# Second half's attention scores: a head's keys split between the upper and the lower 64 rows of the array

**Profile.** How to read it: one execution, slowest core, us unless ns; L and a number is a source line. 1 busy time by engine, 2 the same in 40 slices (tenths; PEclk the granted TensorE clock), 3 DMA queues, 4 the chain that set the end, 5 groups by cost and what they waited for, 6 DMA issues and landing times.

```text
span 3114.5 us, 42272 instructions; the slowest of 8 cores (3101.7 to 3114.5 us)
## 1 busy us (share of the span) xinstructions
PE 2996.7 (96%) x15766; PEld 1388.8 (45%) x15766; DVE 1136.0 (36%) x1715; ACT 1087.7 (35%) x1623; POOL 170.7 (5%) x236
## 2 busy tenths in 40 slices
PE   4999878999999999999999999999999999999997
PEld 3546433444444444444444444444444444444443
DVE  6355455555444444444333225331111111111123
ACT  4255545666555555555434203121001001000102
POOL 1222310000000000000000001100000000000002
PEclk9999889999999999999999999999999999999998
DMA  8864974766767766766665555644344344344352
GB/s 280 255 152 105 224 177 149 176 180 170 183 183 178 184 174 179 186 169 173 187 232 203 179 177 176 221 150 166 146 152 162 139 158 159 140 161 152 145 209 95
DMA packets 295833, 543.91 MB, mean 175 GB/s; under 512 B 222640, under 2 KB 223792, under 8 KB 246480
## 3 DMA queue, kind: packets, MB, share of 16 engines
q1 hardware_dynamic: 283008, 506.46, 53.7%
q0 software_dynamic: 12624, 34.75, 3.5%
HBM read 456.59 MB, written 32.11 MB: 157 GB/s over the span
## 4 chain that ended last, share of the span: by engine, by line
PE 90%; DMA 3%; DVE 3%; issue 2%; ACT 2%; SPq 0%; DVEq 0%; POOLq 0%; ACTq 0%
PE pf L1441 57%; PE pf L1420 13%; PE pf L1464 7%; PE ps_b L1345 2%; PE pr L1271 2%; PE pf L1217 1%; DMA stage<-aw 1%; PE po_b L1368 1%; DMA ptc<-pc 1%; PE pr L1315 1%; PE pr L1306 1%; PE pg L1262 1%; PE pr L1290 1%; DVE att L760 0%; PE pr L1217 0%
## 5 line engine op out<-in xcount | busy, mean ns | idle before, releaser
L1441 PE MATMUL pf<-hsl,ring 128*128 128x512 bf16 x4096 | 895.3, 379 | 0.0
L1441 PE MATMUL pf<-csl,ring 128*128 128x512 bf16 x4096 | 891.8, 379 | 0.0
L695 DVE CAST ring<-stage 128x2048 bf16<-128x2048 f32 x352 | 422.7, 1221 | 946.1 <-PE pf L1441 816.5
L1441 PEld LDWEIGHTS pf<-csl,ring 128*128 128x128 bf16 x4096 | 397.1, 98 | 487.1 <-issue 14.1
L1441 PEld LDWEIGHTS pf<-hsl,ring 128*128 128x128 bf16 x4096 | 395.6, 98 | 490.3 <-issue 22.1
L1420 PE MATMUL pf<-x2T,ring 128*128 128x512 bf16 x2048 | 452.4, 382 | 6.4 <-DVE hsl L850 6.4
L1420 PEld LDWEIGHTS pf<-x2T,ring 128*128 128x128 bf16 x2048 | 200.0, 98 | 244.5 <-issue 13.6
L1087 ACT ACTIVATE hsl<-pf,scales 128x512 bf16<-128x512 f32 x128 | 88.2, 689 | 462.7 <-PE pf L1441 462.0
L1087 ACT ACT_TABLE_LOAD x116 | 148.8, 1283 | 278.0 <-PE pf L1441 278.0
L1087 ACT ACTIVATE csl<-pf,scales 128x512 bf16<-128x512 f32 x128 | 88.2, 689 | 391.2 <-PE pf L1441 390.4
L1464 PE MATMUL pf<-ring,hsl 128*128 128x512 bf16 x1024 | 221.3, 379 | 0.0
(11 more groups left out here) (147 smaller groups left out, 1748.3 us busy)
## 6 DMA issues: line engine op xcount, KB each, us to landing
stage<-fw SPq DMA_DIRECT2D x352, 1024.0 KB, 5.8
stage<-aw SPq DMA_DIRECT2D x32, 1024.0 KB, 7.4
lx<-x_kv SPq DMA_DIRECT2D x33, 512.0 KB, 7.7
xresa<-x_own SPq DMA_DIRECT2D x8, 512.0 KB, 7.2
xp_d<-xresa POOLq DMA_DIRECT2D x8, 512.0 KB, 4.5
xresb<-x_own SPq DMA_DIRECT2D x8, 512.0 KB, 6.6
xp_d<-xresb POOLq DMA_DIRECT2D x8, 512.0 KB, 4.3
xra<-xp_d SPq DMA_DIRECT2D x8, 512.0 KB, 8.0
```

Of the source, the lines that this page charges most:

```text
L695: v.tensor_copy(dst, stage[STAGE_OF[p]][:, :]).then_inc(s_cast, 1)
L1441: ins = t.matmul(pf[2 * (m % 2) + th][:, :], cut(wt, k, 128), src[:, k * 1024 + th * 512:k * 1024 + th * 512 + 512], start=(k == 0), stop= ...
```

**Timings so far.**

| what | value |
|---|---|
| time, median of 3 runs | 3116.51 us (3111.93 to 3121.01) |
| profiled execution: its time, its span | 3116.0 us, 3114.5 us |
| TensorE (PE) busy | 2996.7 us, 96% |
| VectorE (DVE), ScalarE (ACT) busy | 36%, 35% |
| middle stage, 770 to 1020 us: PE busy, DMA busy, granted TensorE clock | 250.0 of 250 us, 0.72, 1.00 (2.4 GHz) |
| PE busy in the score matmuls (L1345), 520 to 1520 us | 80.3 us |
| chain that ended last: PE in all, L1345 | 90%, 2% |

**Task.**

```python
kc = conv(x, Wconv, stride 3); k_tmp = concat([x[:, :1], kc])
q, k, v = x @ Wq.T, k_tmp @ Wk.T, k_tmp @ Wv.T          # 16 heads of 64
scores = einsum('bhqd,bhkd->bhqk', q, k) * HD ** -0.5 + mask * -1e9
o = einsum('bhqk,bhkd->bhqd', softmax(scores), v)
x = x + layernorm(o @ Wo.T + bo)
h = silu(w1(xn) * s1) * (w2(xn) * s2)                    # xn: layernorm of x, 1024 -> 4096
h = gelu(h1(h)); h = gelu(h2(h))                         # 4096 -> 4096, twice
x = x + layernorm(w3(h))                                 # 4096 -> 1024
```

**Patch.** A head's keys now lie in both halves of the partitions: columns 0 to 511 and 1024 on in partitions 0 to 63, columns 512 to 1023 in 64 to 127, and both heads of the pair stand beside each other along the columns. The queries are loaded twice, into both halves of the partitions, in two buffers of 512 queries each. A step's second piece reads partitions 64 to 127, the others 0 to 63. The output buffer of a pair of heads becomes two of 512 columns, stored one by one.

```diff
-        kb = [at(f"kb{i}", TOP + 2816 * i, TKP, BF16) for i in range(2)]
+        kb = [at(f"kb{i}", TOP + 3584 * i, 2 * 896, BF16) for i in range(2)]
...
-        oT = [at(f"oT{i}", TOP + 29440 + 2048 * i, 1024, BF16) for i in range(2)]
+        oT = [at(f"oT{i}", TOP + 30976 + 1024 * i, 512, BF16) for i in range(2)]
...
-            def load_kvq(hp):
+            def load_kv(hp):
...
-                sy.dma_start(kb[k][:, :], k_d[hp]).then_inc(s_kvq[k], 16)
-                sy.dma_start(vb[k][:, :], v_d[hp]).then_inc(s_kvq[k], 16)
-                sy.dma_start(qb[k][:, :], q_d[hp, :, 1024:2048]).then_inc(s_kvq[k], 16)
+                heads = k_d[hp].rearrange("(h p) c -> p h c", h=2)
+                mine = kb[k][:, :].rearrange("p (h c) -> p h c", h=2)
+                sy.dma_start(mine[0:64, :, 0:512], heads[:, :, 0:512]).then_inc(s_kv[k], 16)
+                sy.dma_start(mine[64:128, :, 0:512], heads[:, :, 512:1024]).then_inc(s_kv[k], 16)
+                sy.dma_start(mine[0:64, :, 512:896], heads[:, :, 1024:TKP]).then_inc(s_kv[k], 16)
+                sy.dma_start(vb[k][:, :], v_d[hp]).then_inc(s_kv[k], 16)
+
+            def load_q(n):
+                hp, part = divmod(n, 2)
+                if n >= 2:
+                    sy.wait_ge(s_s, 8 * (n - 1))
+                heads = q_d[hp, :, 1024 + 512 * part:1536 + 512 * part].rearrange("(h p) c -> p h c", h=2)
+                for rows in (0, 64):
+                    sy.dma_start(qb[part][rows:rows + 64, :].rearrange("p (h c) -> p h c", h=2),
+                                 heads).then_inc(s_qb[part], 16)
...
-            load_kvq(0)
-            load_kvq(1)
+            load_kv(0)
+            load_q(0)
+            load_q(1)
+            load_kv(1)
...
                             transpose_b(hs - B0 - 1)
+                            if (hs - B0) % 8 == 1 and 1 <= (hs - B0) // 8 < 15:
+                                load_q((hs - B0) // 8 + 1)
...
-            for hp in range(8):
-                g.wait_ge(s_oev, 2 * (hp + 1))
-                g.dma_start(o_d[8:16, :, hp, :].rearrange("t p q -> p t q"),
-                            oT[hp % 2][:, :].rearrange("p (t q) -> p t q", t=8)).then_inc(s_ost[hp % 2], 16)
+            for n in range(16):
+                hp, half = divmod(n, 2)
+                g.wait_ge(s_oev, n + 1)
+                g.dma_start(o_d[8 + 4 * half:12 + 4 * half, :, hp, :].rearrange("t p q -> p t q"),
+                            oT[half][:, :].rearrange("p (t q) -> p t q", t=4)).then_inc(s_ost[half], 16)
...
                 if i % 16 == 0:
-                    t.wait_ge(s_kvq[k], 48 * (hp // 2 + 1))
+                    t.wait_ge(s_kv[k], 64 * (hp // 2 + 1))
+                if i % 8 == 0:
+                    t.wait_ge(s_qb[jj // 4], 32 * (hp + 1))
...
-                for c0 in range(0, w, 512):
+                for c0, rows, at0 in ((0, 0, 0), (512, 64, 0), (1024, 0, 512)):
                     c1 = min(w, c0 + 512)
-                    ins = t.matmul(ps_b[:, c0:c1], qb[k][hh * 64:hh * 64 + 64, jj * 128:(jj + 1) * 128],
-                                   kb[k][hh * 64:hh * 64 + 64, c0:c1], start=True, stop=not on_pe or c1 <= m0)
+                    if c0 < w:
+                        ins = t.matmul(ps_b[:, c0:c1],
+                                       qb[jj // 4][rows:rows + 64, hh * 512 + (jj % 4) * 128:hh * 512 + (jj % 4 + 1) * 128],
+                                       kb[k][rows:rows + 64, hh * 896 + at0:hh * 896 + at0 + c1 - c0],
+                                       start=True, stop=not on_pe or c1 <= m0)
```

More of the change, by code:

```diff
@@ L228, in build_core_program @@
         s_st = sems("kvq_out", 6)
-        s_kvqa, s_kvq = sems("kvqa_in", 3), sems("kvq_in", 2)
+        s_kvqa, s_kv, s_qb = sems("kvqa_in", 3), sems("kv_in", 2), sems("qb_in", 2)
         s_pta, s_ptb = sems("pta_in", 8), sems("ptb_in", 3)
@@ L290, in build_core_program @@
                 [at(f"ptc{i}", STAGE + 3072 * i, 1536, BF16) for i in range(4)]]
-        kb = [at(f"kb{i}", TOP + 2816 * i, TKP, BF16) for i in range(2)]
[L293 to L296, removed]
-        oT = [at(f"oT{i}", TOP + 29440 + 2048 * i, 1024, BF16) for i in range(2)]
+        kb = [at(f"kb{i}", TOP + 3584 * i, 2 * 896, BF16) for i in range(2)]
+        vb = [at(f"vb{i}", TOP + 7168 + 2816 * i, TKP, BF16) for i in range(2)]
+        qb = [at(f"qb{i}", TOP + 12800 + 2048 * i, 1024, BF16) for i in range(2)]
+        p_b = [at(f"pb{i}", TOP + 16896 + 2816 * i, TKP, BF16) for i in range(2)]
+        pt_b = [at(f"ptb{i}", TOP + 22528 + 2816 * i, TKP, BF16) for i in range(3)]
+        oT = [at(f"oT{i}", TOP + 30976 + 1024 * i, 512, BF16) for i in range(2)]
         woT = [at("woa", 12288, 8192, BF16), at("wob", TOP, 8192, BF16)]
@@ L462, in load_wo @@
                     for s in (s_osta, s_ost)[ch]:
-                        sy.wait_ge(s, 64)
+                        sy.wait_ge(s, (64, 128)[ch])
                     if ch == 0:
@@ L552, in sync_program @@
                         if hs % 16 == B0 + 4 and 1 <= hs // 16 < 7:
-                            load_kvq(hs // 16 + 1)
+                            load_kv(hs // 16 + 1)
                         if B0 < hs <= B0 + 128:
                             transpose_b(hs - B0 - 1)
+                            if (hs - B0) % 8 == 1 and 1 <= (hs - B0) // 8 < 15:
+                                load_q((hs - B0) // 8 + 1)
                         if hs == WO_AT - 4:
@@ L682, in cast @@
                         for s in s_ost:
-                            v.wait_ge(s, 64)
+                            v.wait_ge(s, 128)
                     dst = cut(woT[1], i, 2048)
@@ L1066, in o_out @@
                 a.wait_ge(s_pv, 8 * (n + 1))
-                if half == 0 and hp >= 2:
-                    a.wait_ge(s_ost[hp % 2], 16 * (hp // 2))
-                a.activation(cut(oT[hp % 2], half, 512), po_b[:, :], AF.Copy, bias=0.0, scale=1.0).then_inc(s_oev, 1)
+                if hp:
+                    a.wait_ge(s_ost[half], 16 * hp)
+                a.activation(oT[half][:, :], po_b[:, :], AF.Copy, bias=0.0, scale=1.0).then_inc(s_oev, 1)
             def gate_silu(ch, s):
```

**Effect.** The kernel now needs 0.67% less time.

The changed kernel takes 0.9933 of the time before (95% interval 0.9915 to 0.9952), which is 20.9 us of 3116.51 us (15.0 to 26.5). It took 3094.85, 3095.29 and 3098.98 us; two further executions, in which one die ran at a lower granted clock, count in the median of all five, 3098.98 us, and such executions are left out here and in all that follows.

A forecast was written before the change was run, and what follows sets the result against it. TensorE was taken to set the pace from 515 to 1540 us; 59,392 hidden columns make 24.7 us, nothing is added on TensorE, and 3116.5 less 24.5 gives 3092 us, expected between 3086 and 3104.

The forecast's parts named there:

- Score steps priced by the columns of their upper rows: Second half's score steps between feed-forward matmuls: pieces run side by side, the 1280 wide step falling from 0.65 to 0.43 us.
- the change of matmul kind: In each score step, switching to another kind of matmul was said to take about 0.11 us beyond the columns.
- Doubled queries and split keys not waited for: Extra transfers for score steps, issued some seven steps ahead, should cause no waits; no time was added for them.
- The rival: Score steps: softmax and transpose land late under extra small transfers, TensorE waits, time stays 3117 us; chance within 0.3%: 0.08.
- The whole of it reaching the end: Over 16 heads, 59,392 hidden columns or 24.7 us; 24.5 us taken off the kernel's 3116.5 us.

**Why the prediction was right.**

**The main cause.** The kernel got 20.9 us faster because the second piece of each score step now runs on the lower 64 rows of TensorE's array while the first runs on the upper 64, in a stretch where TensorE hardly waited: half a microsecond before, in some 1000 us. With every other part of the change kept and only the second piece put back on the upper rows, the stretch of the scores went back from 982.08 to 1003.41 us (1003.65 us before), and the whole kernel to 3124.3 us, no faster than before.

**Score steps priced by the columns of their upper rows: right.** The 1280 wide step was to fall from 0.65 to 0.43 us. It fell from 0.64 to 0.43 us, and all 128 steps from 72.9 to 47.9 us, 25.0 us where 24.7 us was forecast. Steps of 768, 896 and 1024 columns all take 0.32 us now, which is 512 columns at 2.4 GHz (0.21 us) and 0.11 us; this time beyond the columns stayed as it was. The prediction put it down to the change of matmul kind, which no run tested. In a 1408 wide step on core 5 the first two matmuls now start 3 ns apart (1000.632 and 1000.635 us); before, both on the same rows, they started 226 ns apart (1001.603 and 1001.829 us, a 1280 wide step). The Trainium skill, TensorEngine Tiling (Array Packing), section Tiling Modes, says that different tiles of the array can run weight loads and matmuls in parallel. For the matmuls this trace agrees. For the weight loads it decides nothing: before, two loads of a step, both on the same rows, already overlapped (starts 15 ns apart, 1001.599 and 1001.614 us, 0.09 us each).

**Doubled queries and split keys not waited for: right.** With those parts kept and the overlap alone taken away, the stretch was that of before to 0.3 us, so they cost nothing there. The rival, that the probabilities' transposes would come late under the extra small transfers, showed once on two of the eight cores: TensorE waited 1.6 us for one on the slowest core, and 0.3 us on another. It need not come from the extra transfers: one core of the kernel without them (old layout, shorter maximum) waited 2.2 us for transposes, and with them and the shorter maximum no core waited for one.

**The whole of it reaching the end: the term that was mis-sized.** The sum took 24.5 us (24.7 us of columns, rounded down without a reason given), as if TensorE set the pace in all 128 steps. In the first 30, which ride in the gate stage, a second chain was nearly as long: VectorE's maximum, a table load, the exponential, another table load, SiLU and the product, for which the next block of matmuls waits. In one step before, the product ended 0.12 us ahead of the mask matmul; that step's scores then got 0.22 us shorter and the chain did not, so TensorE waited. Over the 30 steps the time from the mask matmul (which adds the mask behind the scores) to the next block rose from 3.1 to 6.6 us, so that the stretch gained 21.6 us. Shortening that chain alone (maximum over 512 columns) took these 6.6 us to 2.4 us and the stretch to 977.95 us; the same edit on the kernel before took only 0.7 to 1.1 us off its stretch. The slack was to be read in the rows of before, from the end of each product to the block that waited for it; the total of PE's waits, half a microsecond, says that a chain does not bind, not how near it is to binding.

**What to carry to other kernels.**

Where matmuls contract over 64 rows and TensorE sets the pace, place pieces that write different banks on alternate halves of the array; price them by the columns of the busier half plus the time beyond the columns that a pair which already runs so shows. Then, before taking the whole sum, measure in each stage how long before its use the runner-up chain delivers: a saving per step beyond that slack turns into a wait. Read the result from the start of the stretch to its end on one core, for the whole kernel's scatter of some microseconds hides what a change in one stage does.

**What the runs showed that was not expected.**

The wait feeds itself in part. In the changed kernel the maximum of one step in the gate stage (core 1) began 0.83 us after the mask matmul (597.08 to 597.91 us), since VectorE was still at the products of the block before (596.58 and 1.41 us); the same step before the change had 0.46 us there (602.77 to 603.23 us). With the shorter maximum, where TensorE did not wait, it is 0.62 us (606.42 to 607.04 us, core 5). So about half of the delay comes with the shorter scores, which let the mask matmul start earlier than the products end, and the other half goes with the waits. The waits are mostly too short for the waits view, which lists 0.9 us of them on core 5: the mask matmul's record covers most of each, and only the distances between starts show the 3.5 us that came back.

The stretch repeats very closely: 977.95 us on all eight cores with the shorter maximum, while the whole span of these cores runs from 3079.3 to 3094.0 us.
